# Layer norm, state-space scan and ternary feed-forward on eight cores: signs moved behind the layer norm, first tiles and tables fetched in order of use, states summed by identity matmuls

**Profile.** The page is one execution under the profiler, slowest core; times in us unless marked ns, Lnnn a source line. Parts: engine busy times, 40 slices in busy tenths (PEclk is TensorE's granted clock), DMA queues, the critical chain, the costliest instruction groups (busy, mean ns, idle before and its releaser), DMA issues.

```text
span 6084.6 us, 70618 instructions; the slowest of 8 cores (6033.1 to 6084.6 us)
## 1 busy us (share of the span) xinstructions
PE 4790.5 (79%) x19328; PEld 1999.1 (33%) x19328; DVE 5194.1 (85%) x5577; ACT 4243.2 (70%) x5566; POOL 554.0 (9%) x1052
## 2 busy tenths in 40 slices
PE   2655666477775778578888968889999989999998
PEld 1322222123332233233333423333333433434333
DVE  5727788999997889889999999999999999999980
ACT  4758899899998997647887568758885334666320
POOL 0000111000001110010000011110000010000000
PEclk8777888789997889788999989978887877888787
DMA  6677899756669998682223367862224374222338
GB/s 189 125 161 190 215 208 218 209 181 193 191 187 223 221 220 241 186 197 84 74 74 116 117 144 133 163 148 71 68 71 122 105 163 118 71 71 73 94 102 177
DMA packets 399609, 899.64 MB, mean 148 GB/s; under 512 B 77552, under 2 KB 208880, under 8 KB 393328
## 3 DMA queue, kind: packets, MB, share of 16 engines
q0 software_dynamic: 150768, 443.61, 34.1%
q1 hardware_dynamic: 248448, 451.51, 24.3%
HBM read 956.68 MB, written 149.03 MB: 182 GB/s over the span
## 4 chain that ended last, share of the span: by engine, by line
DVE 29%; ACT 24%; issue 17%; DMA 17%; PE 11%; DVEq 1%; SPq 1%; ACTq 0%; POOL 0%; POOLq 0%
DVE dA L763 12%; ACT dA L977 7%; DVE xb L763 6%; DMA guf<-sg 6%; DMA dnf<-sg 5%; PE pb L626 5%; ACT xb L984 5%; ACT sg L865 4%; DVE xb L777 3%; PE pb L638 3%; ACT L977 2%; PE pb L566 2%; DVE xb L751 2%; DVE xb L782 2%; ACT L992 1%
## 5 line engine op out<-in xcount | busy, mean ns | idle before, releaser
L615 PE MATMUL pb<-act,ring 128*128 128x512 bf16 x8192 | 2058.6, 418 | 312.3 <-DVE pch L802 281.4
L977 ACT ACTIVATE dA<-delta,a_sb 128x512 f32<-128x512 bf16 x2048 | 1327.8, 710 | 486.4 <-DVE xb L763 472.2
L566 PE MATMUL pb<-act,ring 128*128 128x512 bf16 x4096 | 1068.8, 424 | 522.9 <-ACT zs L938 241.6
L615 PEld LDWEIGHTS pb<-act,ring 128*128 128x128 fp8e4 x8192 | 853.0, 105 | 1513.0 <-issue 1086.8
L763 DVE TENSOR_TENSOR_SCAN dA<-dA,hcar,xb 128x512 f32<-128x512 f32 x1024 | 1229.7, 1262 | 7.0 <-DVE xb L751 5.3
L984 ACT ACTIVATE xb<-dA 128x2048 bf16<-128x2048 f32 x384 | 734.0, 1911 | 611.6 <-DVE dA L763 610.6
L626 PE MATMUL pb<-pch,ring 128*128 128x512 bf16 x4096 | 1003.2, 413 | 83.5 <-DMA ring<-dnf 48.1
L566 PEld LDWEIGHTS pb<-act,ring 128*128 128x128 bf16 x4096 | 425.9, 107 | 1138.2 <-issue 785.2
L777 DVE TENSOR_TENSOR xb<-xb,ctab 128x2048 bf16<-128x2048 bf16 x512 | 613.8, 1199 | 52.5 <-ACT xb L984 52.5
L751 DVE TENSOR_TENSOR xb<-dxb,bt 128x2048 bf16<-128x2048 bf16 x512 | 625.3, 1221 | 35.9 <-DVE dxb L742 22.3
L626 PEld LDWEIGHTS pb<-pch,ring 128*128 128x128 fp8e4 x4096 | 426.9, 104 | 655.2 <-issue 423.8
(11 more groups left out here) (83 smaller groups left out, 2823.2 us busy)
## 6 DMA issues: line engine op xcount, KB each, us to landing
ring<-win POOLq DMA_DIRECT2D x256, 512.0 KB, 8.6
sgf<-wgu SPq DMA_DIRECT2D x256, 512.0 KB, 5.2
ring<-guf POOLq DMA_DIRECT2D x256, 512.0 KB, 3.9
sgf<-wd SPq DMA_DIRECT2D x128, 512.0 KB, 7.3
ring<-dnf POOLq DMA_DIRECT2D x128, 512.0 KB, 4.6
ring<-wo POOLq DMA_DIRECT2D x128, 512.0 KB, 7.7
guf<-sg SPq DMA_DIRECT2D x256, 128.0 KB, 5.3
pch<-xrow SPq DMA_DIRECT2D x16, 1024.0 KB, 15.9
```

The source lines that it names most:

```text
L566: m = e.matmul(bank, ring[:, n % 4, k * 128:(k + 1) * 128], act[:, k, :], start=(k == 0), stop=(k == KD - 1))
L615: m = e.matmul(bank, ring8[:, n % 4, o:o + 128], act[:, k, :], start=(k == 0), stop=(k == KD - 1))
L977: e.activation(dA[:, g % 2, s, :], delta[:, i % 2, :], AF.Exp, scale=a_sb[:, i % KDI, n:n + 1]).then_inc(S["exp"], 1)
```

**Old kernel.**

- time, median of 3 runs (lowest to highest): 6081.49 us (6060.45 to 6083.32)
- the profiled execution's own time: 6086.18 us
- its span, slowest core: 6084.6 us
- spans of the 8 cores: 6033.1 to 6084.6 us
- granted TensorE clock, mean over each core: cores 0 to 3: 0.888 to 0.895; cores 4 to 7: 0.846 to 0.858
- busy, share of the span, core 5: TensorE 79%, VectorE 85%, ScalarE 70%, GpSimd 9%

**Computes.**

```python
def reference(hidden, in_proj_w, conv_w, conv_b, x_proj_w, dt_proj_w, dt_proj_b, A_log, D, out_proj_w, W_g, W_u, W_d):
    x  = hidden                                   # (8, 2048, 2048)
    xn = layernorm(x)
    # branch 1: selective scan, 4096 channels, 16 states each
    xi, z = split(xn @ in_proj_w.T)
    xi = silu(causal_conv4(xi) + conv_b)
    dt_lo, B, C = split(xi @ x_proj_w.T)          # 128, 16, 16
    delta = softplus(dt_lo @ dt_proj_w.T + dt_proj_b)
    for t in tokens:                              # h: (channels, 16)
        h = h * exp(delta[t] * A) + delta[t] * B[t] * xi[t]
        y[t] = sum(h * C[t], axis=states)
    b1 = ((y + xi * D) * silu(z)) @ out_proj_w.T
    # branch 2: ternary feed-forward, hidden size 8192
    xq = activation_quant(rms_norm(xn))           # 8-bit steps
    p  = silu(xq @ sign(W_g).T) * (xq @ sign(W_u).T)
    return x + b1 + p @ sign(W_d).T
```

**Change tried.** The number of sign pieces made ahead of the loop goes from 12 to 4, and these are made at the end of the first projection instead of between the row tiles; the loop makes two a slot as before, and three from slot 128 on. All row tiles are asked for first. The first two channel tiles are fetched during the projection, ahead of the tables, and the B and C tables are fetched quarter by quarter in turn. The four products h C of a slot are no longer added by VectorE: TensorE multiplies each by the identity matrix and accumulates the 16 of a channel tile in a PSUM bank (two banks, used in turn); VectorE then skips and gates from PSUM, up to two slots later. The buffer of products goes from two slots to three. The matmuls that make delta lose their two fixed banks and take, as the others do, the bank of the six that was taken longest ago. Phases and sizes of all else are unchanged.

```diff
@@ -28,7 +28,7 @@
 G = NC * SL
 MAGIC = 12582912.0
 N_PIECE = 384
-EARLY_SIGNS = 12
+EARLY_SIGNS = 4
 
 
 PHASES = (
@@ -80,58 +80,78 @@
 def signs_due(g):
     if g < 0:
         return EARLY_SIGNS
-    return min(N_PIECE, EARLY_SIGNS + 2 * (g + 1))
+    return min(N_PIECE, EARLY_SIGNS + 2 * (g + 1) + max(0, g + 1 - SL))
...
+    def add(item, allowed):
+        first[item] = state["piece"]
+        state["piece"] += PIECES[item[0]]
+        mine = [b for b in order if b in allowed][:2 if item[0] == "gu" else 1]
         need = {}
         for b in mine:
             if b in used:
                 need[used[b][0]] = max(need.get(used[b][0], 0), used[b][1])
-            used[b] = release
+            used[b] = release(item)
+            order.remove(b)
+            order.append(b)
         banks[item], waits[item] = mine, sorted(need.items())
-    return first, banks, waits, piece
-
-
-FIRST, BANKS, FREED, N_W = tables()
+
+    for j in range(KDI):
+        add(("x0", 0, j), range(4))
+    used[4] = used[5] = ("xpe", 1)
+    for i in range(2):
+        add(("dt", 0, i), range(6))
+    for g in range(G):
+        now = projecting(g)
+        if now and now[0] not in xpw:
+            xpw[now[0]] = sorted({used[4], used[5]})
+            used[4] = used[5] = ("xpe", now[0] + 1)
+        for item in dt_items(g) + work(g):
+            add(item, range(4) if now else range(6))
+    for m in range(16):
+        add(("out", 3, m), range(6))
+    return first, banks, waits, xpw
+
+
+FIRST, BANKS, FREED, XP_FREED = tables()
 
 _CACHE = {}
@@ -217,7 +237,7 @@
         wxr = sb("wxr", [128, 8, 160], BF16)
         wdtr = sb("wdtr", [128, 4, 128], BF16)
         dA = sb("dA", [128, 2, 4, T], F32)
-        xb = sb("xb", [128, 2, 4, T], BF16)
+        xb = sb("xb", [128, 3, 4, T], BF16)
         sgf = sb("sgf", [128, 2, 1024], F32)
         sg8 = sb("sg8", [128, 2, 1024], FP8)
         xpre = sb("xpre", [128, 2, 516], F32)
@@ -347,18 +365,10 @@
 
             for tt in range(4):
                 load_rows(tt)
+            for tt in range(4, 12):
+                load_rows(tt)
             load_sign(0)
             load_sign(1)
-            for tt in range(4, 8):
-                load_rows(tt)
-            for n in range(4):
-                load_sign(n + 2)
-                store_sign(n)
-            for tt in range(8, 12):
-                load_rows(tt)
-            for n in range(4, EARLY_SIGNS):
-                load_sign(n + 2)
-                store_sign(n)
             store_ln(0)
             for j in range(KDI):
                 if j == 9:
@@ -368,21 +378,27 @@
                     store_ln(1)
                 if j == 18:
                     store_ln(2)
+                if j == 6:
+                    load_xc(0)
+                if j == 7:
+                    load_xc(1)
+                if j == 29:
+                    store_ln(3)
+                if j == KDI - 1:
+                    for n in range(EARLY_SIGNS):
+                        load_sign(n + 2)
+                        store_sign(n)
                 if j >= 1:
                     store_x(j - 1)
             store_x(KDI - 1)
-            store_ln(3)
             store_bc(0)
             for q in range(4):
                 tables_b(0, q)
-            for q in range(4):
                 tables_c(0, q)
-            load_xc(0)
-            load_xc(1)
-
-            for g in range(G + 2):
+
+            for g in range(G + 4):
                 c, i, q = g // SL, g // 4, g % 4
-                if q == 1 and 1 <= i <= NC * KDI:
+                if q == 3 and 1 <= i <= NC * KDI:
                     j = i - 1
                     e.wait_ge(S["gate"], j + 1)
                     e.dma_start(out=ygsp[j // KDI][:, (j % KDI) * T:(j % KDI + 1) * T],
@@ -397,7 +413,7 @@
                 for n in z_items(g - 1):
                     e.wait_ge(S["ze"], n + 1)
                     e.dma_start(out=zsp[n], in_=zs[:, n % 2, :]).then_inc(s_zst[n % 2], 16)
-                if q == 0 and i + 2 < NC * KDI:
+                if q == 3 and i + 2 < NC * KDI:
                     load_xc(i + 2)
                 if q == 2 and i < NC * KDI:
                     if i >= 2:
@@ -582,15 +597,26 @@
 
             def dt_proj(i):
                 c = i // KDI
+                item = ("dt", 0, i)
                 if i % KDI == 0:
                     e.wait_ge(S["xpe"], c + 1)
+                wait_banks(item)
+                e.wait_ge(s_wdt[i % 4], 16 * (i // 4 + 1))
+                e.matmul(pb[BANKS[item][0]][:], wdtr[:, i % 4, :], dtlo[:, c % 2, :],
+                         start=True, stop=True).then_inc(S["dtp"], 1)
+
+            def states_sum(g):
+
+                i, q = g // 4, g % 4
                 if i == 0:
                     e.wait_ge(S["te"], 4 * NT)
-                if i >= 2:
-                    e.wait_ge(S["dlt"], i - 1)
-                e.wait_ge(s_wdt[i % 4], 16 * (i // 4 + 1))
-                e.matmul(pb[6 + i % 2][:], wdtr[:, i % 4, :], dtlo[:, c % 2, :],
-                         start=True, stop=True).then_inc(S["dtp"], 1)
+                if q == 0 and i >= 2:
+                    e.wait_ge(S["y"], i - 1)
+                e.wait_ge(S["hc"], g + 1)
+                for s in range(4):
+                    m = e.matmul(pb[6 + i % 2][:], identb[:], xb[:, g % 3, s, :],
+                                 start=(q + s == 0), stop=(q == 3 and s == 3))
+                m.then_inc(S["ns"], 1)
 
             def item_work(item):
                 kind, c, i = item
@@ -654,12 +678,16 @@
             dt_proj(0)
             dt_proj(1)
             for g in range(G):
-                if g % 4 == 0 and g // 4 + 2 < NC * KDI:
-                    dt_proj(g // 4 + 2)
+                if g >= 2:
+                    states_sum(g - 2)
+                for item in dt_items(g):
+                    dt_proj(item[2])
                 for item in work(g):
                     item_work(item)
                 for n in x_items(g - 3):
                     x_proj(n)
+            states_sum(G - 2)
+            states_sum(G - 1)
             for m in range(16):
                 item_work(("out", 3, m))
@@ -746,9 +774,9 @@
                 if i % KDI == 0:
                     e.wait_ge(s_bt[q], 16 * (c + 1))
                 e.wait_ge(S["dx"], i + 1)
-                if g >= 2:
-                    e.wait_ge(S["acc"], g - 1)
-                e.tensor_tensor(xb[:, g % 2, :, :], dxb[:].unsqueeze(1).broadcast_to([128, 4, T]),
+                if g >= 3:
+                    e.wait_ge(S["ns"], g - 2)
+                e.tensor_tensor(xb[:, g % 3, :, :], dxb[:].unsqueeze(1).broadcast_to([128, 4, T]),
                                 bt[:, 4 * q:4 * q + 4, :], ALU.mult).then_inc(S["dbx"], 1)
 
             def scan(g):
@@ -760,14 +788,14 @@
                     h0 = 0.0 if c == 0 else hcar[:, j, 4 * q + s:4 * q + s + 1]
                     if c > 0 and s == 0:
                         e.wait_ge(S["hcar"], g - SL + 1)
-                    m = e.tensor_tensor_scan(xb[:, g % 2, s, :] if c == NC - 1 else d, d, xb[:, g % 2, s, :],
+                    m = e.tensor_tensor_scan(xb[:, g % 3, s, :] if c == NC - 1 else d, d, xb[:, g % 3, s, :],
                                              h0, ALU.mult, ALU.add)
                 m.then_inc(S["scan"], 1)
 
-            def states_sum(g):
+            def h_c(g):
 
                 c, i, q = g // SL, g // 4, g % 4
-                x = xb[:, g % 2, :, :]
+                x = xb[:, g % 3, :, :]
                 if i % KDI == 0:
                     e.wait_ge(s_ct[q], 16 * (c + 1))
                 if c < NC - 1:
@@ -775,25 +803,18 @@
                 else:
                     e.wait_ge(S["scan"], g + 1)
                 e.tensor_tensor(x, x, ctab[:, 4 * q:4 * q + 4, :], ALU.mult).then_inc(S["hc"], 1)
-                e.wait_ge(S["hc"], g + 1)
-                if q == 0:
-                    e.tensor_tensor(yacc[:], x[:, 0:2, :], x[:, 2:4, :], ALU.add).then_inc(S["acc"], 1)
-                else:
-                    e.tensor_tensor(x[:, 0:2, :], x[:, 0:2, :], x[:, 2:4, :], ALU.add).then_inc(S["t1"], 1)
-                    e.wait_ge(S["t1"], 3 * i + q)
-                    e.wait_ge(S["acc"], g)
-                    e.tensor_tensor(yacc[:], yacc[:], x[:, 0:2, :], ALU.add).then_inc(S["acc"], 1)
-                if q == 3:
-                    e.wait_ge(S["acc"], g + 1)
-                    e.tensor_tensor(ysum[:], yacc[:, 0, :], yacc[:, 1, :], ALU.add).then_inc(S["ys"], 1)
-                    e.wait_ge(S["ys"], i + 1)
-                    e.scalar_tensor_tensor(ysum[:], xcl[:, i % 3, :], d_sb[:, i % KDI:i % KDI + 1], ysum[:],
-                                           ALU.mult, ALU.add).then_inc(S["y"], 1)
-                    e.wait_ge(S["y"], i + 1)
-                    stored(e, s_zl, i)
-                    if i >= 2:
-                        stored(e, s_yg, i - 2)
```

(71 more changed lines are left out.)

**Estimate beforehand.** It took ScalarE and transfers to bound the kernel up to 2500 us, then VectorE with TensorE close behind; 6081 - 60 - 40 - 75 + 50 gives 5955 us, put at 5930, 8 times in 10 between 5750 and 6080.

**Outcome.** New time over old: 0.963, so faster.

The change makes the kernel faster: by comparison within the same series, its time is 0.963 of the kernel before, 95% interval 0.9581 to 0.9679. The profiled execution took 5847.36 us, against 6086.18 before. (The median of its three timings is 6120.73 us, because in two of them, of 6120.73 and 6452.18 us, cores of one die were held at a lower clock, 0.80 to 0.87; the ratio leaves these out.)

What follows compares the result with a forecast made beforehand.

Steps and rivals of the forecast that it cites:

- The terms for the late slots: From 2500 us on: 75 us gained up to 4000 us, then 50 us lost, weighing both clocks.
- those for the slots before them: From 500 to 2500 us: 40 us gained, since ScalarE and the sign transfers stay.
- VectorE gives up 1.3 us of a slot, TensorE gets 0.9 to 1.1 us.: Per slot of some 10 us: wide adds leave VectorE, about 650 us in all; four more matmuls go to TensorE.
- From 2500 to 4000 us 75 us gained; after that 80 us gained or 80 lost, depending on the clock, taken as 50 lost.: Late slots: TensorE rises to about 89% by 4000 us; then core 0 gains, core 5 becomes TensorE-bound and loses.
- The 50 us lost: From 4000 us: core 0's gain of some 80 us weighed against core 5's loss of about 80 us.
- From 500 to 2500 us, 40 us gained.: Earlier slots: little of VectorE's relief reaches the end, as ScalarE and sign transfers stay; 40 us gained.
- Ahead of the loop, 75 us saved less 15.: Before the loop: waits for sign transfers and first channel tile go, 75 us; four signs ending the projection cost some 15.
- The strongest way to be slower, a low clock from 2500 us on and stalls from summing in lockstep.: Denser TensorE stream draws the 0.80 clock, late stretches become TensorE-bound, stalls eat all gains: 6120 us; slower 0.09.

**Why the prediction was right, and where its terms were not.**

The forecast was a gain of about 150 us, to 5930 us. The measured ratio of 0.963 is a gain of about 225 us, and the profiled execution took 5847 us: direction and range held. That the total came so near is in part luck. The terms for the late slots were some 260 us too cautious, those for the slots before them some 200 us too hopeful, and the two errors mostly cancelled.

The main cause of the gain was named rightly: the adds over the states leave VectorE. They were 675 us of its time (the forecast summed them to about 650), and on core 0 the time from slot 188 to the end fell from 3461 to 3177 us. With the matmul sum alone, signs and fetches as before, the kernel took 0.948 of the time before; with the moved signs and fetches alone, 1.011. So the sum is the whole gain, and the rest of the change made the kernel slower.

*VectorE gives up 1.3 us of a slot, TensorE gets 0.9 to 1.1 us.* Right. Over the 324 slots from 188 on, VectorE's busy time fell by 437 us, 1.35 us a slot, and the identity matmuls took 0.257 us each there, 1.03 us a slot. The fall in time on core 0, 284 us, is 0.9 us a slot: not all of the relief, because TensorE is now the fullest engine, busy for 94 to 95% of the stretch. With half of the identity matmuls left out this stretch became 70 us shorter while TensorE's work there fell by 126.

*From 2500 to 4000 us 75 us gained; after that 80 us gained or 80 lost, depending on the clock, taken as 50 lost.* Much too little; this is the step that was mis-sized on the side of the gain. The 50 us lost stood on a pair of cores at the low clock, and in the profiled execution there was none: all eight cores were granted 0.918 to 0.921. But for a core at the higher clock, too, the two terms add up to 155 us, and core 0 gained 284 from slot 188 on. TensorE had been busy 2864 of 3461 us there and had room for four matmuls a slot. The forecast also kept all matmuls at their old price, 0.234 us at best. The large ones became cheaper instead: with the granted clock at 0.98 after, against 0.93 on core 0 and 0.85 on core 5 before, all 13,732 matmuls of the stretch took 3011 us on core 7, 0.219 us each, against 0.230 and 0.253. The lower clock of core 5 had cost nothing while VectorE set the pace: before the change the 24 slots from 326 on took 239 us on the core at 0.79 and 239 us on a core at 0.94. So the slots at the low clock were no measure of what VectorE's relief would bring at the higher one.

*From 500 to 2500 us, 40 us gained.* Wrong in sign. Slots 0 to 127 took 23 us more; that VectorE's relief would bring little there was said. Slots 128 to 169 took 173 us more, 698 for 525. The forecast did not ask what three sign pieces a slot would do. ScalarE signs a piece only when the store of the one two before it has landed, and the pieces took 5.4 us each in the mean, so that a slot with three lasts some 16 us. In the chain of that stretch the stores of the signs are 48%. With 2.25 pieces a slot in place of three and nothing else changed, the same 42 slots took 586 us for 691, and the kernel took 0.947 of the time before in place of 0.963.

*Ahead of the loop, 75 us saved less 15.* Right for the start: the first scan comes at 379 us where it came at 461, 82 us sooner. What the four signs cost was not measured apart; a sign store of 38 us stands in the chain right behind the first scan, and so counts in the first slots. And most of the 82 us did not reach the end, since the loop went on waiting for signs: the last piece came 36 us sooner, at 2517 us for 2553, with the loop at slot 169 instead of 185.

*The strongest way to be slower, a low clock from 2500 us on and stalls from summing in lockstep.* It did not happen in the profiled execution: TensorE was busy 95% of the late slots at a clock of 0.98.

**What to carry to other kernels.**

Work that leaves the fullest engine is worth only what the next engine leaves room for: before moving it, add it to the receiver's load per step, at each clock that the trace shows, since the price of a matmul while TensorE waits need not be its price when it is kept fed (here 0.230 us before and 0.219 after on cores at the higher clock). A background job with its own round trip, here 5.8 us a piece at two a step and 5.4 at three, may come hardly faster when more is asked for per step; the steps wait instead, so spread it over as many steps as its deadline allows. Time saved ahead of a stretch that waits for such a job can be lost again there, as most of the 82 us was here. And read a change of several parts by stages cut at the same step of the loop: the total of -239 us hid a -325, a -82 and a +173. Compare cores at like clocks as well: 33 of the 325 us were the difference of two cores of the kernel before, at 0.85 and 0.93.

**What the runs showed of the hardware.**

A TensorE at two clocks can give the same time, if another engine sets the pace. Of the kernel before, windows of the scan line alone, the same 24 slots, from 326 on, on core 0 and on core 5, the clock being the third number from the end:

```profile
4044.10:4283.30 239.20, 115.27 (x96) 0.94 0.23 71
```

```profile
4064.20:4303.40 239.20, 115.29 (x96) 0.79 0.24 73
```

Once TensorE sets the pace, the clock counts in full: 209 us at 1.00 and 260 us at 0.80. The same 24 slots with the sum on TensorE (the change with the slower pace of signs), on core 0 and on core 6 of one execution:

```profile
3954.70:4163.90 209.20, 115.29 (x96) 1.00 0.30 92
```

```profile
3928.10:4188.40 260.30, 115.20 (x96) 0.80 0.24 74
```

On core 0 the granted clock was higher where TensorE had fewer gaps: from slot 188 to the end it was busy 83% of the time at a mean clock of 0.93 before, and 94% at 0.98 after, that is, nearly all of it at the level of 2.4 GHz, on a chip with all eight cores in the same matmuls. The Trainium skill (TensorE: Matmul & The Clock Gate, Part 1: The HAM clock gate) says that the default is throttled and activity releases the throttle; the rise on core 0 agrees with this. Core 5 of the kernel before, busy 95% from 4000 to 5750 us at a clock of 0.80, shows that few gaps alone do not bring the higher clock. The same part of the Trainium skill advises to budget 1.95 GHz for sustained dense matmuls on all cores at the default power profile; cores 4 and 5 of the kernel before, at 0.80 of 2.4 GHz there, come near it, and the eight cores of the change in its profiled execution, at 0.98 or 0.99 from slot 188 to the last scan, do not agree. Which power profile this chip had, and what held the cores that were at 0.80, no run shows.

An identity matmul over 512 columns took a little more of TensorE's busy time than a large matmul over as many: from slot 188 on, on core 7, 1,301 of them in groups of four took 333.8 us, 0.257 us each, and 6,144 of those for gate and up took 1358.7 us, 0.221 us each. VectorE's skip step, reading the sum from PSUM, took 742 ns, against 751 ns from SBUF before.
